# First phase of a graph kernel: groups of four blocks instead of two, thirteen slots for turned blocks, and one PSUM bank in four copied by VectorE

### What is the reference?

```python
e = concat([par_u[0]*par_u[1]*(diag_u*x_u @ W_u) + x_u, par_i[0]*par_i[1]*(diag_i*x_i @ W_i) + x_i])
h = adj @ (adj.T @ e)                                  # L0: a product with adj.T, then one with adj
x = norm(x + norm(h)*gamma + beta + x)
x = norm(x + 1 - 0.1*x - 0.01*sum(x*(adj @ x)))        # L1
h2 = (adj @ x + x) / clip(rowsum(adj) + 1, 1)          # L2, row sums of adj
z = relu(concat([x, h2]) @ W + b); x = norm(x + z / max(|z|, 1e-12))
T1 = adj @ x; T2 = 2*adj @ T1 - x; T3 = 2*adj @ T2 - T1  # L3
x = norm(x + x@w[0] + T1@w[1] + T2@w[2] + T3@w[3] + bias)
```

### Which lines change?

- `GROUPS`: after the first ten blocks, one group of two blocks and 22 groups of four. TensorE does all `u_part` of a group, then all `turn_block`, then all `h_part`.
- The turned ring has 13 slots instead of 12; one of the natural slots moves out of `blk` to `nat_far`.
- `h_part` runs nine blocks behind `u_part`, and `u` of odd columns is kept in a second buffer (`u_of`).
- ScalarE copies three of the four turned banks of a block, VectorE the fourth (`copy_last`, semaphore `last_evacuated`).
- VectorE sums the rows of the first three blocks of a group, copies the four fourth banks, adds the first `h`, sums the rows of the fourth block, and adds the other `h`.
- `u_turn_back` of a finished column stands after the second `turn_block` of the group.

```diff
--- before.py
+++ after.py
@@ -52,11 +52,13 @@
     REACH = 12
     HOLD, HELD = (3, 5), 3
     HT = TB // 2
-    RING, NAT, NAT_FAR = 12, 6, 2
+    RING, NAT, NAT_FAR = 13, 6, 3
     SLOTS = 16
     BLOCKS = NB * NB
     COLUMN = NB // 2
-    assert NB % 2 == 0 and RING >= NB + 2 and RING + NAT - NAT_FAR == SLOTS
+    BEHIND, BY_ACT = NB - 1, TB - 1
+    GROUPS = [range(NB, NB + 2)] + [range(n, n + 4) for n in range(NB + 2, BLOCKS, 4)]
+    assert NB % 2 == 0 and RING >= BEHIND + 4 and RING + NAT - NAT_FAR == SLOTS
 
 
     at_dram = nc.dram_tensor("a_transposed", [NB, NB, P, TB * BLK], F32, kind="Internal").ap()
@@ -87,6 +89,7 @@
         u_turned = sb("u_turned", [P, BLK])
         x_turned = u_turned[0:F, :]
         ta, tb_, tc, centred = (sb(f"temp{k}", [P, TB, F]) for k in range(4))
+        u_of = [centred, u_rows]
         stats = sb("stats", [P, TB, nc.vector.BN_STATS_DIM])
         mean_var = sb("mean_var", [P, TB, nc.vector.BN_AGGR_DIM])
         row_sum = sb("row_sum", [P, TB])
@@ -162,6 +165,7 @@
         u_ready = sem("u_ready")
         turned = sem("turned")
         at_evacuated = sem("at_evacuated")
+        last_evacuated = sem("last_evacuated")
         at_stored = [sem(f"at_stored{k}") for k in range(RING)]
         multiplied = sem("multiplied")
         h_added = sem("h_added")
@@ -289,6 +293,16 @@
 
 
 
+
+        def h_after(four):
+
+            before = [m for m in range(BLOCKS - NB) if m + BEHIND <= four[-1]]
+            return [m for m in before if m + BEHIND >= four[0] or four[0] == NB]
+
+        def column_done(four):
+
+            return [n // NB for n in (NB - 1, *range(NB, BLOCKS)) if n % NB == NB - 1
+                    and (n in four or four[0] == NB and n < NB)]
 
         def nat_slot(n):
 
@@ -436,21 +450,23 @@
 
             def store(n):
                 j, i = divmod(n, NB)
-                act.wait_ge(at_evacuated, TB * (n + 1))
+                act.wait_ge(at_evacuated, BY_ACT * (n + 1))
+                act.wait_ge(last_evacuated, n + 1)
                 act.dma_start(at_dram[i, j], blk[:, n % RING].rearrange("p t n -> p (t n)"))\
                     .then_inc(at_stored[n % RING], 16)
 
+            ends = [*range(0, NB, 2), *(four[0] for four in GROUPS)]
             for n in range(BLOCKS):
                 if n >= RING:
                     act.wait_ge(multiplied, n - RING + 1)
                     act.wait_ge(at_stored[n % RING], 16 * (n // RING))
-                for t in range(TB):
+                for t in range(BY_ACT):
                     act.wait_ge(turned, TB * n + t + 1)
                     nc.scalar.activation(blk[:, n % RING, t, :], ps_t[t][:, :], ACT.Copy)\
                         .then_inc(at_evacuated, 1)
-                    if t == 0 and n % 2 == 1:
+                    if t == 1 and n > 0 and n not in ends:
                         store(n - 1)
-                if n % 2 == 1:
+                if n + 1 in ends or n == BLOCKS - 1:
                     store(n)
                 if n == NB + 1:
                     load_rows_of_l0()
@@ -520,8 +536,10 @@
             def turn_block(n):
                 pe.wait_ge(nat_loaded[n % NAT], 16 * (n // NAT + 1))
                 for t in range(TB):
-                    if n > 0:
-                        pe.wait_ge(at_evacuated, TB * (n - 1) + t + 1)
+                    if n > 0 and t < BY_ACT:
+                        pe.wait_ge(at_evacuated, BY_ACT * (n - 1) + t + 1)
+                    elif n > 0:
+                        pe.wait_ge(last_evacuated, n)
                     for c in range(TB):
                         mm = pe.transpose(ps_t[t][:, c * P:(c + 1) * P], nat(n)[:, c, t * P:(t + 1) * P],
                                           ident[:, :])
@@ -548,11 +566,12 @@
 
             def h_part(n):
                 pe.wait_ge(u_ready, n // NB + 1)
-                pe.wait_ge(at_evacuated, TB * (n + 1))
+                pe.wait_ge(at_evacuated, BY_ACT * (n + 1))
+                pe.wait_ge(last_evacuated, n + 1)
                 if n > 1:
                     pe.wait_ge(h_added, n - 1)
                 for t in range(TB):
-                    mm = pe.matmul(ps_h[n % 2][half(t), :], u_rows[:, t, :], blk[:, n % RING, t, :],
+                    mm = pe.matmul(ps_h[n % 2][half(t), :], u_of[n // NB % 2][:, t, :], blk[:, n % RING, t, :],
                                    start=t < 2, stop=t >= TB - 2)
                 mm.then_inc(multiplied, 1)
 
@@ -574,15 +593,17 @@
                     u_part(n)
                     if n + 2 < NB:
                         times_w(n + 2)
-            for p in range(COLUMN, BLOCKS // 2):
-                u_part(2 * p)
-                u_part(2 * p + 1)
-                if p % COLUMN == 0:
-                    u_turn_back(p // COLUMN - 1)
-                turn_block(2 * p)
-                turn_block(2 * p + 1)
-                h_part(2 * p - NB)
-                h_part(2 * p + 1 - NB)
+            for four in GROUPS:
+                for n in four:
+                    u_part(n)
+                for n in four:
+                    turn_block(n)
+                    if n == four[1]:
+                        for j in column_done(four):
+                            if j < NB - 1:
+                                u_turn_back(j)
+                for n in h_after(four):
+                    h_part(n)
             u_turn_back(NB - 1)
             pe.wait_ge(u_ready, NB)
 
@@ -705,7 +726,8 @@
 
             row_0 = [[b for b in range(len(blocks)) if blocks[b][0] == 0 and blocks[b][1] == r]
                      for r in range(NB - 2)]
-            pe.wait_ge(at_evacuated, TB * BLOCKS)
+            pe.wait_ge(at_evacuated, BY_ACT * BLOCKS)
+            pe.wait_ge(last_evacuated, BLOCKS)
             last_h_part(0)
             for e in range(NB):
                 i = NB - 1 - e
@@ -778,7 +800,14 @@
 
             def copy_u_rows(j):
                 dve.wait_ge(u_back, j + 1)
-                V.reduce_sum(u_rows[:, :, :], back_halves[j % 2], AX.X).then_inc(u_ready, 1)
+                V.reduce_sum(u_of[j % 2][:, :, :], back_halves[j % 2], AX.X).then_inc(u_ready, 1)
+
+            def copy_last(n):
+                if n >= RING:
+                    dve.wait_ge(multiplied, n - RING + 1)
+                    dve.wait_ge(at_stored[n % RING], 16 * (n // RING))
+                dve.wait_ge(turned, TB * (n + 1))
+                V.tensor_copy(blk[:, n % RING, BY_ACT, :], ps_t[BY_ACT][:, :]).then_inc(last_evacuated, 1)
 
             def sum_rows(n):
 
@@ -787,27 +816,42 @@
                 V.reduce_sum(row_part[:, i * TB:(i + 1) * TB, j], nat(n), AX.X).then_inc(nat_summed, 1)
 
             copy_x_in(0)
+            copy_last(0)
             copy_x_in(1)
             make_e(0)
+            copy_last(1)
             make_e(1)
             for p in range(COLUMN):
                 later = [i for i in (2 * p + 2, 2 * p + 3) if i < NB]
+                if p > 0:
+                    copy_last(2 * p)
+                for i in later[:1]:
+                    copy_x_in(i)
+                if p > 0:
+                    copy_last(2 * p + 1)
+                for i in later[1:]:
+                    copy_x_in(i)
                 sum_rows(2 * p)
                 for i in later:
-                    copy_x_in(i)
+                    make_e(i)
                 sum_rows(2 * p + 1)
-                for i in later:
-                    make_e(i)
             copy_u(0)
-            for p in range(COLUMN, BLOCKS // 2):
-                sum_rows(2 * p)
-                sum_rows(2 * p + 1)
-                if p % COLUMN == 0:
-                    copy_u_rows(p // COLUMN - 1)
-                if p % COLUMN == COLUMN - 1:
-                    copy_u(p // COLUMN)
-                add_h(2 * p - NB)
-                add_h(2 * p + 1 - NB)
+            for four in GROUPS:
+                for n in four[:-1]:
+                    sum_rows(n)
+                for j in column_done(four):
+                    if j > 0:
+                        copy_u(j)
+                for n in four:
+                    copy_last(n)
+                    if n == four[1]:
+                        for j in column_done(four):
+                            if j < NB - 1:
+                                copy_u_rows(j)
+                for n in h_after(four):
+                    add_h(n)
+                    if n == h_after(four)[0]:
+                        sum_rows(four[-1])
             copy_u_rows(NB - 1)
 
             roots = [0]
```

### What does the profiler show before the change?

One profiled execution on the slowest core, in us unless ns is written; L12 is line 12 of the kernel. 1 busy time (PEld: TensorE's weight loads), 2 busy tenths in 40 slices (PEclk: granted clock), 3 DMA queues, 4 the chain that ended last, 5 costly groups with the idle time before them and its releaser, 6 DMA issues.

```text
span 1551.0 us, 17460 instructions
## 1 busy us (share of the span) xinstructions
PE 1500.3 (97%) x6598; PEld 702.8 (45%) x6598; DVE 600.2 (39%) x1233; ACT 248.0 (16%) x492; POOL 61.6 (4%) x66
## 2 busy tenths in 40 slices
PE   6999999999999989999999899999999999999998
PEld 4655555555555533324444344443444444444333
DVE  4655565555555567333332443232111021110422
ACT  2443433434334310000000001000000000000000
POOL 0000000000000012100000010010000000000000
PEclk8999999999999999999999999999999999999999
DMA  9999999999999979998788487886288868988996
GB/s 324 412 386 408 408 409 399 389 396 390 393 384 397 342 301 404 421 421 329 290 307 294 163 327 282 297 295 236 102 330 303 311 227 335 339 315 298 362 416 244
DMA packets 119075, 519.08 MB, mean 335 GB/s; under 512 B 16684, under 2 KB 17748, under 8 KB 68948
## 3 DMA queue, kind: packets, MB, share of 16 engines
q1 hardware_dynamic: 102512, 412.68, 71.6%
q10 hardware_dynamic: 16484, 105.31, 16.2%
HBM read 411.79 MB, written 106.17 MB: 334 GB/s over the span
## 4 chain that ended last, share of the span: by engine, by line
issue 99%; POOLq 0%; POOL 0%; DVE 0%
POOL power_out L404 0%; POOLq L402 0%; POOLq L404 0%; DVE rows L855 0%; POOL ident L397 0%; POOLq L399 0%; POOL ident L399 0%; POOLq L1071 0%
## 5 line engine op out<-in xcount | busy, mean ns | idle before, releaser
L689 PE MATMUL ps_u<-blk,vectors 128*128 128x512 f32 (+1 forms) x2000 | 736.2, 595 | 1.6 <-DVE part L1014 1.0
L689 PEld LDWEIGHTS ps_u<-blk,vectors 128*128 128x128 f32 (+1 forms) x2000 | 296.6, 173 | 394.8 <-issue 390.5
L449 ACT ACTIVATE blk<-ps_turn 128x512 f32<-128x512 f32 x400 | 202.6, 605 | 339.0 <-PE ps_turn L526 339.0
L1014 DVE TENSOR_TENSOR part<-part,ps_u 64x512 f32<-64x512 f32 (+1 forms) x45 | 30.4, 685 | 350.7 <-PE ps_u L689 350.1
L555 PE MATMUL ps_h<-blk,u_rows 128*64 128x512 f32 x720 | 164.4, 598 | 0.0
L787 DVE TENSOR_REDUCE row_part<-blk 128x4 f32<-128x2048 f32 x68 | 152.4, 2279 | 0.4
L526 PE MATMUL ps_turn<-ident,blk 128*128 128x128 f32 x1088 | 128.1, 276 | 6.8 <-DMA blk<-in_adj 6.8
L526 PEld LDWEIGHTS ps_turn<-ident,blk 128*128 128x128 f32 x1088 | 120.1, 142 | 26.6 <-issue 25.8
L771 DVE TENSOR_TENSOR part<-part,ps_h 128x512 f32<-128x512 f32 x80 | 55.0, 688 | 189.7 <-PE ps_h L555 189.7
L538 PE MATMUL ps_u<-blk,e 128*64 128x512 f32 x544 | 125.3, 601 | 0.0
L404 POOL TENSOR_TENSOR power_out<-power_in,minus_half 128x4 f32<-128x4 f32 x60 | 60.9, 1015 | 1485.7 <-DVEq L817 1485.7
(11 more groups left out here) (100 smaller groups left out, 602.1 us busy)
## 6 DMA issues: line engine op xcount, KB each, us to landing
blk<-a_transposed SPq DMA_DIRECT2D x291, 1024.0 KB, 6.4
a_transposed<-blk ACTq DMA_DIRECT2D x100, 1024.0 KB, 9.2
blk<-in_adj SPq DMA_DIRECT2D x68, 1024.0 KB, 13.4
nat_far<-in_adj SPq DMA_DIRECT2D x32, 1024.0 KB, 13.8
out<-rows SPq DMA_DIRECT2D x10, 128.0 KB, 4.2
rows<-in_x SPq DMA_DIRECT2D x1, 256.0 KB, 6.0
w2x<-in_L_gnn_W ACTq DMA_DIRECT2D x4, 16.0 KB, 8.5
w3x<-in_L_gnn_weight ACTq DMA_DIRECT2D x4, 16.0 KB, 8.2
```

The costliest lines, as they stand in the source:

```text
L449: nc.scalar.activation(blk[:, n % RING, t, :], ps_t[t][:, :], ACT.Copy)\
L689: mm = pe.matmul(acc, left, tiles[:, t, :], start=first, stop=last)
L1014: V.tensor_tensor(part[parts, cols], part[parts, cols], ps_both[r % 2][parts, :], ALU.add)\
```

### How long did it take before?

| | before |
|---|---|
| median of 3 runs | 1551.43 us (1551.27 to 1556.48) |
| profiled execution, its own time | 1552.89 us |
| span of the profile | 1551.0 us |
| TensorE busy (matmul) | 1500.3 us, 97% |
| VectorE busy | 600.2 us, 39% |
| ScalarE busy | 248.0 us, 16% |
| turned banks copied by ScalarE (L449) | 400 of 605 ns |
| 50:500 us: TensorE busy | 450 of 450 us |
| 50:500 us: data moved by DMA | 386 to 411 GB/s in stretches of 50 us |
| last block of the first phase stored (issue) | at 546.35 us |

### Faster or slower?

New time over old: 1.0282, so slower.

The changed kernel took 1598.4 us (median of 9 runs, 1594.04 to 1606.92) beside 1555.9 us for the kernel before on the same chip: a ratio of 1.0282 on record, with a 95% interval from 1.0262 to 1.0303 (the two medians alone give 1.0273). The prediction was 1555 us.

What follows compares the result with a forecast made beforehand. The prediction took TensorE to set the first phase's pace, 10.66 us a pair without load waits. From 1551.4 us it took 9 saved and added 13 of stall: 1555 us, 8 times in 10 between 1543 and 1566.

Steps and rivals of the forecast that it cites:

- Saved by changing less often between u, turn and h: First phase, TensorE: 45 cycles of u, turn and h become 23, about 0.4 us saved for each of 22, 9 us.
- The stall of the fourth `h_part` behind the row sum: Groups of four: fourth `h_part` waits for VectorE's second add behind `sum_rows`, about 0.6 us in 21 groups, 13 us.
- The bank copies are nearly neutral: Turns: three copies by ScalarE and a store issue just fit one block's turn; no term in the sum.
- The sweeps behind the phase stay as they are: After the first phase: the sweeps were to stay unchanged, with no term in the sum.
- The loads are in time: First phase: a block lands 12.6 us after issue, a pair leaves it about 26 us; no load term in the sum.
- the way to slower: Bursts of four loads: third block has about 15 us against 12.6 us landing; a microsecond late in most groups gives 1570 us.

### Why was the prediction wrong?

The prediction was 1555 us, between 1543 and 1566 us, with "within 0.5%" as the likeliest outcome. The kernel took 1598.4 us, 2.8% more than before. The main cause is that TensorE waits about 2.1 us in nearly every group of four for the load of its last block. From 100 to 500 us, 17 such waits held its weight loads for 40.3 us, of which 17 x 0.28 us are the usual gap between weight loads: 35.5 us, or 2.1 us each. From 60 to 560 us it was 22 waits, 53.1 us, or 46.9 us beyond the usual gap; the first phase became 48.8 us longer. With the four stores of a group issued behind the turns instead of during them, and nothing else changed, the kernel took 1556.6 us beside 1553.0 us for the kernel before; the cause is that the loads share DMA with large-packet stores just when one of them is needed first.

- **Saved by changing less often between u, turn and h** (foretold: about 0.4 us for each of 22 cycles, 9 us). Right in kind: with load waits and the row sum's wait gone, a group took 21.02 us against 21.32 us for two pairs, 0.30 us or 7 us in all. The cost of a change was overrated by a quarter.
- **The stall of the fourth `h_part` behind the row sum** (foretold: 0.6 us in 21 groups, 13 us). Right in kind, a little overrated: with the stores issued behind the turns, cutting that sum to 32 of 512 columns took 9.9 us off the time, 0.47 us a group. In the changed kernel as it is, though, this stall isn't paid on top: it lies between the turn that issues the late load (307.08 us) and the `u_part` that waits for it (325.51 us), so by the loop described below it only shortens the wait for the load; this was not measured by itself.
- **The bank copies are nearly neutral** (foretold). Right within 0.3%: with groups of two and all the rest of the change the kernel took 1556.1 us, a ratio of 1.0016 (1.0004 to 1.0027).
- **"The sweeps behind the phase stay as they are"**. Right to about a microsecond: from the end of the first phase to the end of the span are 1000.8 us before and 1002.0 us after.
- **The loads are in time** (foretold: the sum had no term for them; only the way to slower gave the third block 15 us against a landing of 12.6 us, and 1570 us if it came one microsecond late). This step failed, in three ways. The block that comes late is the fourth of a group and not the third: the third's load landed after 6.1 us, while the fourth's, issued one turned block later, landed after 18.4 us and was due after about 16.3 us (an estimate from the start of the third `u_part` at 321.69 us and 1.72 us for one). The bound of 12.6 us was a median of the old pattern, with two loads and two stores in 10.66 us, and was used for one with twice as many in a burst; 12.6 us was no property of a load. And the wait is not a constant added to a group, but closes a loop. The load is issued when the group's second block has been turned (307.08 us), lands 18.4 us later (325.5), then comes the last `u_part` (1.9 us) and two turns (3.6 us), then the next such load is issued (331.12): 24.0 us. From 119 to 566 us these loads landed after 17.7 us in the median and were issued 23.5 us apart on average. What the loop adds to the landing is 331.1 - 325.5 = 5.6 us; with late stores a group took 21.48 us, so by an estimate from these two numbers up to about 15.9 us of landing are covered, and whatever goes beyond that lengthens every group.

Why it landed so late: from 312 to 323 us the store queue moved 3.53 MB with 489 packets and the load queue 1.04 MB with 514, as a store's packet has 8 KB and a load's 2 KB. With stores in packets of 2 KB, issued as in the changed kernel, the queues moved 1.65 and 1.57 MB, the load of the fourth block landed after 10.9 us, and the first phase ended at 558.4 us instead of 599.0 us. DMA's speed was not the limit: it moved 359 GB/s from 100 to 500 us in the changed kernel, 398 GB/s in the kernel before, and 398 GB/s again in the one with late stores and the short row sum, whose groups took 21.0 us. The average was enough, but the load that was needed first was served behind stores that nothing waited for soon. The stores are not all of it: from 305 us to its landing the load queue moved 3.12 MB, though this load and the one before it are 2.10 MB, so part of what was issued behind it went ahead of it. What decides this order was not tested.

### What carries over to other kernels?

A landing time in a profile belongs to the pattern of issues it was read from. When a change makes loads come in larger bursts, work out anew, for the load that is needed first: the bytes of its own queue (here a megabyte issued behind it counted too), and what the other queue sends meanwhile, by packets and not by bytes. When large-packet stores share DMA with small-packet loads on the critical path, issue the stores after those loads, or give both the same packet size; and look for a loop in which a slot's release starts the very load that the next release waits for.

### What was not expected of the hardware?

- With both queues busy, packets of the two queues went in nearly equal numbers in both cases seen: 489 of mostly 8 KB to 514 of mostly 2 KB (77% of the bytes to the stores), and 822 to 786 at 2 KB each (51%).
- The smaller packets cost little speed here: from 100 to 500 us the kernel with 2 KB stores moved 389 GB/s, the one with late 8 KB stores 391 GB/s, both with groups of about 21.5 us.
- After a stretch with little under way a burst started slowly: the first load was issued at 305.34 us and the second at 307.08 us, and DMA moved 53 GB/s from 305 to 307 us, 245 GB/s from 307 to 309 us and 371 GB/s from 309 to 311 us.
- Loads of one queue did not land after just the bytes issued up to them: the second load of the burst landed when 3.12 MB of its queue had moved, with 2.10 MB issued up to it.
